# Graph attention loop: the ends of the segment scans turned by 32x32 blocks on VectorE instead of by TensorE

## The chip, the core and the metric

The kernel runs on one core of one Trainium2 chip. The metric is the device time of one execution in microseconds; several executions give a median. The core's engines are TensorE (PE in the profile, its weight loads PEld), VectorE (DVE), ScalarE (ACT), GpSimd (POOL) and SyncE (SP), which here only issues transfers. Each engine works through its own instructions in order; they wait for each other on semaphores.

## The reference

Two graph layers on 3125 nodes with 128 features and 53125 edges that are sorted by their target node. The first layer is attention with 8 heads of 16 features and a softmax over the edges of each target; the second is a degree-normalized sum. Only the first is touched:

```python
Q_t = Q[targets]; K_s = K[sources]; V_s = V[sources]
scores = jnp.sum(Q_t * K_s, axis=-1) * scale
scores = scores + (edge_features @ We + be)
max_s = jax.ops.segment_max(scores, targets, num_segments=n_nodes)
scores = scores - max_s[targets]
exp_s = jnp.exp(scores)
denom = jax.ops.segment_sum(exp_s, targets, num_segments=n_nodes) + 1e-10
probs = exp_s / denom[targets]
weighted_V = probs[:, :, None] * V_s
aggregated = jax.ops.segment_sum(weighted_V.reshape(n_edges, -1), targets, num_segments=n_nodes)
return aggregated @ Wo + bo
```

## The kernel before

A prologue normalizes the nodes and writes tables of queries and of keys with values to HBM. The attention loop then runs over 32 groups of 1664 edges. A group lies as 128 partitions x T = 13 edges, in the order of the edges: partition p holds 13 edges that follow each other, and partition p + 1 goes on. `step(g, b, ...)` exists once for each engine; b = g % 2 picks the buffer. A group's nodes are a window of 128 rows from the base of the group.

**Scores.** TensorE picks the query of each edge out of the window `qwin` with one-hot matrices `ST` (`query`, L1728) in four chunks of 4, 4, 4 and 1 of the 13 columns. VectorE multiplies each chunk with the gathered keys (L1040), sums by head (L1046), adds the bias (L1061): `sc`, 128 x 8 heads x 13.

**Segment maximum.** It is found by scans. `f1` is a running maximum forward along the 13 edges of a partition, with resets where the target changes (L1069). A segment can go on over many partitions, so the last column of `f1` is turned: TensorE transposes it to 8x128 (`turned_front`, L1735) and VectorE scans it along the partitions with the carry of the group before (`scan_partitions`, L1079 and L1080, into `c1`). TensorE turns `c1` back to 128x8 (L1766), VectorE adds it under a mask and takes the maximum (`backward`, L1086 and L1087), and scans backward (L1088, into `bx`). The same round follows in the other direction: TensorE turns the first column of `bx` (L1776), VectorE scans it backward over the partitions (`scan_partitions_back`, L1099, into `c2`) and forms the exponent of the carry's factor (`dfac`, L1103, L1104), TensorE turns `c2` back (L1778), and `shifted` (L1109 to L1111) gives `z`, the score less its maximum. ScalarE takes the exponential (L1555).

**Sums.** `weigh` (L1124) multiplies the values with the weights, and `window_sums` on TensorE adds them by node into `ps_r` with one-hot matrices `S` (L1747), one group later. In between it has the transposition of the next group's `f1` two columns before the end. Two small products (L1753, L1755) bring the sums of the group before into place in `ps_c`, for nodes that go on over the border.

**Nodes.** For the group before, VectorE takes these over (`carry`, L1130 to L1133), adds the new sums (`add_sums`, L1140) and divides (`average`, L1146 to L1148, into `agn`). In its queue `carry` stands between `scan_partitions` and `backward`, `add_sums` between `backward` and `set_idx`, and `average` behind `shifted`. TensorE transposes `agn` (L1783) and multiplies with the output weights (L1791, L1792). A step later VectorE adds the input rows (`new_rows`, L1157), which `settle` does in front of the last chunk's product, and SP stores them.

**Queues.** TensorE's order in a step is: query chunks 2 and 3; window sums of the group before; transposition of `c1`; the histogram of sources (L1772, 13 bf16 products); transposition of `bx`; transposition of `c2`; query chunk 0 of the next group; transposition of `agn`; bias and query chunk 1; output product; bias. VectorE's order is that of `step` below. SP's order in a turn is: `dloc` of the next group, edge attributes and `qwin` of this one, store of the new rows of two groups back, input rows. GpSimd gathers keys and values a group ahead, 13 indirect transfers in a row, with a few waits that spread them out (`keep_step`).

`Steps` counts VectorE's own instructions: `mark` adds one to a semaphore, `sync` waits for all marked so far, and `then` does both.

Of the kernel before, what the change touches and what calls it, by code (L numbers as in the profile page):

```python
# [57 lines left out]
TV = T - 2  # L58
# [34 lines left out]
NA = 11  # L93
# [47 lines left out]
def build(nc, x, src_t, dst_t, dst_before, dst_after, dst_first, dst_run, src_run, attr, wqkv, bqkv, we, be, wo, bo, w1t, b1,  # L141
# [14 lines left out]
    with ExitStack() as ctx:  # L156
# [82 lines left out]
        c1 = sb("c1", [H, 2, P + 1])  # L239
        c2 = sb("c2", [H, P + 1])  # L240
# [105 lines left out]
        p_v1 = ps_b[0:H, 128:256]  # L346
        p_c1 = ps_b[:, 256:256 + H]
        p_v2 = ps_b[0:H, 288:416]
        p_c2 = ps_b[:, 416:416 + H]
# [381 lines left out]
        def _(pool):  # L731
# [11 lines left out]
            def keep_step(g, t):  # L743

                if t == 0:
                    wait_apart(pool, s_qt, NCH * (g - 1) + 1, (s_pool0, 1))
                if t == 4:
                    wait_apart(pool, s_qt, NCH * g, (s_pool0, 1))
                if t == 8:
                    wait_apart(pool, s_cfT, g, (s_pool0, 1))  # L750
                if t == 11:
                    wait_apart(pool, s_cbT, g, (s_pool0, 1))
# [71 lines left out]
        def _(dve):  # L824
# [7 lines left out]
            pre.mark(V.memset(c1[:], BIG))  # L832
            pre.mark(V.memset(c2[:], BIG))
# [239 lines left out]

            def scan_partitions(g, b, st):

                dve.wait_ge(s_v1T, g + 1)
                if not (known(g) and g < 2):
                    dve.wait_ge(s_cfT, g - 1)
                st.mark(V.tensor_copy(c1[:, b, 0:1], c1[:, 1 - b, P:P + 1]))  # L1079
                V.tensor_tensor_scan(out=c1[:, b, 1:P + 1], data0=lines(g), data1=p_v1, initial=c1[:, 1 - b, P:P + 1],  # L1080
                                     op0=ALU.add, op1=ALU.max).then_inc(s_cf, 1)

            def backward(g, b, st):

                dve.wait_ge(s_cfT, g + 1)
                st.then(V.tensor_tensor(tmp8[:], mask8(fwd_mask, g), p_c1.unsqueeze(2).to_broadcast([P, H, T]), ALU.add))  # L1086
                st.then(V.tensor_tensor(f2[:], f1[:], tmp8[:], ALU.max))  # L1087
                V.tensor_tensor_scan(out=flat(bx)[:, ::-1], data0=reset8(bwd_reset8, g), data1=flat(f2)[:, ::-1],  # L1088
                                     initial=BIG, op0=ALU.add, op1=ALU.max).then_inc(s_v2, 1)
# [7 lines left out]
            def scan_partitions_back(g, b, st):  # L1097
                dve.wait_ge(s_v2T, g + 1)
                V.tensor_tensor_scan(out=c2[:, 0:P][:, ::-1], data0=lines(g + GROUPS), data1=p_v2[:, ::-1],  # L1099
                                     initial=BIG, op0=ALU.add, op1=ALU.max).then_inc(s_cb, 1)  # L1100
                dve.wait_ge(s_cb, g + 1)

                st.then(V.tensor_tensor(dfac[:], c1[:, b, 0:1], c2[:, 0:1], ALU.subtract))  # L1103
                V.tensor_scalar(dfac[:], dfac[:], 0.0, None, ALU.min).then_inc(s_dfac, 1)  # L1104

            def shifted(g, b, st):

                dve.wait_ge(s_cbT, g + 1)
                st.then(V.tensor_tensor(tmp8[:], mask8(bwd_mask, g), p_c2.unsqueeze(2).to_broadcast([P, H, T]), ALU.add))  # L1109
                st.then(V.tensor_tensor(tmp8[:], bx[:], tmp8[:], ALU.max))  # L1110
                V.tensor_tensor(z[:], sc[:], tmp8[:], ALU.subtract).then_inc(s_z, 1)  # L1111
# [63 lines left out]
            def step(g, b, edges=True, nodes=True, more=True, far=True, old=True):  # L1175
# [9 lines left out]
                if nodes:  # L1185
                    carry(g - 1, 1 - b, B)
                if edges:
                    backward(g, b, A)
                if nodes:
                    add_sums(g - 1, 1 - b, B)  # L1190
                if edges:
                    if far:
                        set_idx(g + 2, b, s_idx)
                    scan_partitions_back(g, b, A)
                    shifted(g, b, A)
                if nodes:
                    average(g - 1, 1 - b, B)
                    B.check(NB)
# [470 lines left out]
        def _(pe):  # L1669
# [62 lines left out]
            def turned_front(g):  # L1732

                pe.wait_ge(s_v1, g + 1)
                M.transpose(p_v1, f1[:, :, T - 1], ident[:]).then_inc(s_v1T, 1)  # L1735

            def window_sums(g, b, edges=True):
# [4 lines left out]
                for t in range(T):  # L1742
                    if t == TB:
                        pe.wait_ge(s_wv, 2 * g + 2)
                    if edges and t == TV:
                        turned_front(g + 1)
                    mm = M.matmul(ps_r[:, 0:C + 1], S[:, b, t, :], wv[:, t, :], start=(t == 0), stop=(t == T - 1))  # L1747
# [9 lines left out]
            def step(g, b, edges=True, nodes=True, more=True):  # L1757
# [4 lines left out]
                elif edges:  # L1762
                    turned_front(g)
                if edges:
                    wait_apart(pe, s_cf, g + 1, (s_part, 1))
                    M.transpose(p_c1, c1[:, b, 0:P], ident[0:H, 0:H]).then_inc(s_cfT, 1)  # L1766

# [7 lines left out]
                    pe.wait_ge(s_v2, g + 1)  # L1775
                    M.transpose(p_v2, bx[:, :, 0], ident[:]).then_inc(s_v2T, 1)  # L1776
                    wait_apart(pe, s_cb, g + 1, (s_part, 1))
                    M.transpose(p_c2, c2[:, 1:P + 1], ident[0:H, 0:H]).then_inc(s_cbT, 1)  # L1778
# [191 lines left out]
```

## Time and profile before

| | |
|---|---|
| median of 3 runs | 1029.56 us (1023.46 to 1030.98) |
| profiled execution | 1027.68 us, span 1025.1 us |
| PE busy | 828.9 us (81%) |
| DVE busy | 725.2 us (71%) |
| POOL busy | 613.6 us (60%) |
| ACT busy | 387.2 us (38%) |
| TensorE's granted clock, mean | 0.758 |
| attention loop | from about 60 to 715 us of the span |

The span runs from the first to the last instruction. Matmuls overlap with each other and their ends are modelled, so a busy TensorE is not one at its peak; what counts is which wait ends last. The granted clock is a share of 2.4 GHz; 0.50 is the level of 1.2 GHz.

### The profile page before, as it was taken

The page shows a single profiled execution, that of the slowest core. Times are in us where ns is not written, and L with a number is a line of the kernel's source. Part 1 is how long each engine was busy: PE and PEld are TensorE (multiplying, and loading weights), DVE is VectorE, ACT ScalarE, POOL GpSimd, SP SyncE. Part 2 cuts the span into 40 slices and gives each one's busy share as a digit, 9 for nine tenths or more (in the row PEclk, how much of TensorE's full clock was granted, in tenths as well). Part 3 has the DMA queues.
Part 4 walks back from the last instruction along what each step waited for, and adds up shares of the span by engine and source line. Part 5 has one row for each costly group of instructions (what it writes and reads, how often), then busy time and mean ns, then how long its engine had stood idle before and what let it go on. Part 6 is the DMA issues. An engine that isn't in the chain of part 4 may idle for free.

```text
span 1025.1 us, 19879 instructions
## 1 busy us (share of the span) xinstructions
PE 828.9 (81%) x4796; PEld 716.1 (70%) x4796; DVE 725.2 (71%) x2575; ACT 387.2 (38%) x1069; POOL 613.6 (60%) x597
## 2 busy tenths in 40 slices
PE   5449878987888789878887888796569899988983
PEld 2248867876778678867776777786448677776863
DVE  8747766677657766776577656775798877887853
ACT  3623233224322332233224322430666554655540
POOL 0277667667766676677666666660046667666662
PEclk9856676667666766676667666767679999999997
DMA  5894454445344544453435444530232222222221
GB/s 160 187 201 110 128 146 115 120 111 152 113 117 114 145 120 120 116 151 109 117 112 152 115 120 107 154 100 12 66 101 57 66 54 66 61 61 63 55 68 31
DMA packets 103350, 109.51 MB, mean 107 GB/s; under 512 B 36803, under 2 KB 81807, under 8 KB 103311
## 3 DMA queue, kind: packets, MB, share of 16 engines
q0 software_dynamic: 25600, 66.10, 23.7%
q1 hardware_dynamic: 77719, 43.07, 16.1%
q8 instruction: 11, 0.18, 0.1%
q14 instruction: 20, 0.16, 0.0%
HBM read 97.94 MB, written 11.16 MB: 106 GB/s over the span
## 4 chain that ended last, share of the span: by engine, by line
PE 36%; DMA 17%; issue 13%; POOL 12%; SPq 11%; DVE 8%; DVEq 1%; ACT 1%; POOLq 0%
PE ps_q L1728 18%; POOL kv L802 12%; DMA qwin<-q_tab 11%; PE ps_c L1712 6%; DMA kv<-hs_tab,idx 4%; SPq L561 3%; PE ps_f L1791 2%; PE ps_f L1792 2%; PE ps_c L1708 2%; SPq L575 1%; SPq L568 1%; DVE sc L1046 1%; SPq L597 1%; SPq L577 1%; SPq L589 1%
## 5 line engine op out<-in xcount | busy, mean ns | idle before, releaser
L763 POOL DMA_INDIRECT kv<-kv_tab,idx x416 | 442.5, 1064 | 246.0 <-issue 118.5
L1728 PE MATMUL ps_q<-qwin,ST 128*128 128x128 f32 x832 | 209.4, 435 | 65.5 <-DMA qwin<-q_tab 65.5
L802 POOL DMA_INDIRECT kv<-hs_tab,idx x176 | 170.9, 971 | 149.8 <-DMA hs_tab<-qkv 63.9
L1536 ACT ACTIVATE S<-iota,nloc 128x128 f32<-128x128 f32 x384 | 122.1, 389 | 314.7 <-PE ps_r L1747 314.4
L1728 PEld LDWEIGHTS ps_q<-qwin,ST 128*128 128x128 f32 x832 | 184.1, 327 | 68.8 <-issue 67.7
L1040 DVE TENSOR_TENSOR prod<-kv,ps_q 128x512 f32<-128x512 f32 (+1 forms) x128 | 74.6, 583 | 165.9 <-PE ps_q L1728 165.4
L1747 PE MATMUL ps_r<-wv,S 128*128 128x137 f32 x832 | 138.6, 331 | 0.0
L1747 PEld LDWEIGHTS ps_r<-wv,S 128*128 128x128 f32 x832 | 136.3, 244 | 0.2
L1880 PE MATMUL ps_r<-qkv,xt 128*128 128x128 f32 x800 | 92.0, 275 | 0.8 <-ACT xt L1638 0.8
L1880 PEld LDWEIGHTS ps_r<-qkv,xt 128*128 128x128 f32 x800 | 90.6, 192 | 1.1 <-issue 1.1
L1712 PEld LDWEIGHTS ps_c<-we,attr_s 128*128 128x128 f32 (+1 forms) x256 | 63.0, 321 | 26.7 <-DMA attr_s<-in_attr 19.0
L1712 PE MATMUL ps_c<-we,attr_s 128*128 128x32 f32 (+1 forms) x256 | 65.8, 378 | 18.8 <-DMA attr_s<-in_attr 18.8
L1627 ACT ACTIVATE S<-iota,rest_nloc 128x128 f32<-128x128 f32 x176 | 56.3, 388 | 53.3 <-PE ps_f L1872 53.3
L1046 DVE TENSOR_REDUCE sc<-prod 128x32 f32<-128x512 f32 (+1 forms) x128 | 71.3, 577 | 0.0
L1891 PE MATMUL ps_f<-kv,S 128*128 128x128 f32 x352 | 47.0, 294 | 27.6 <-DMA kv<-hs_tab,idx 27.6
L1436 DVE TENSOR_SCALAR ST<-bwd_reset 128x800 bf16<-128x800 f16 x128 | 56.4, 441 | 17.2 <-PE ps_q L1863 17.1
L1891 PEld LDWEIGHTS ps_f<-kv,S 128*128 128x128 f32 x352 | 44.3, 206 | 31.3 <-issue 20.1
L1124 DVE TENSOR_TENSOR wv<-kv,wv 128x1024 f32<-128x1024 f32 x64 | 62.5, 1019 | 0.5 <-ACT wv L1555 0.5
L1437 DVE TENSOR_SCALAR wv<-iota_b,bwd_reset 128x128 bf16<-128x128 bf16 x240 | 61.6, 257 | 0.0
L1539 ACT ACTIVATE S<-S 128x512 f32<-128x512 f32 x96 | 60.5, 630 | 3.0
L1772 PE MATMUL ps_f<-oh_lo,oh_hi 128*50 128x64 bf16 x416 | 56.6, 302 | 0.0
L1772 PEld LDWEIGHTS ps_f<-oh_lo,oh_hi 128*50 128x50 bf16 x416 | 48.9, 172 | 0.7
(263 smaller groups left out, 1190.8 us busy)
## 6 DMA issues: line engine op xcount, KB each, us to landing
dloc_b<-dloc_tab SPq DMA_DIRECT2D x32, 416.0 KB, 4.4
kv<-kv_tab,idx POOLq DMA_INDIRECT x416, 2.8
attr_s<-in_attr SPq DMA_DIRECT2D x32, 192.0 KB
kv<-hs_tab,idx POOLq DMA_INDIRECT x176
kv_tab<-qkv SPq DMA_DIRECT2D x4, 640.0 KB, 3.4
x_tab<-x SPq DMA_DIRECT2D x32, 64.5 KB
qwin<-q_tab SPq DMA_DIRECT2D x32, 64.0 KB, 3.9
xwin<-in_x SPq DMA_DIRECT2D x32, 64.0 KB
```

The lines of the kernel that those rows point to most:

```text
L763: pool.indirect_dma_start(out=kv[:, b, t, :], out_offset=None, in_=kv_tab, in_offset=bass.IndirectOffsetOnAxis(ap=idx[:, b, t:t + 1], axis ...
L802: pool.indirect_dma_start(out=kv[:, j, t, 0:D], out_offset=None, in_=hs_tab, in_offset=bass.IndirectOffsetOnAxis(ap=idx[:, j, t:t + 1], ax ...
L1040: V.tensor_tensor(prod[:, c % 2, 0:w, :], kv[:, b, t0:t1, 0:D], ps_q[c % 2][:, 0:w * D].rearrange("p (t d) -> p t d", d=D), ALU.mult).then ...
L1046: st.mark(V.tensor_reduce(sc[:, :, t0:t1].rearrange("p h t -> p t h"), prod[:, c % 2, 0:t1 - t0, :].rearrange("p t (h d) -> p t h d", d=DH ...
L1124: V.tensor_tensor(w4[:, t0:t1, :, 0:DH], kv[:, b, t0:t1, D:2 * D].rearrange("p t (h d) -> p t h d", d=DH), w4[:, t0:t1, :, DH:DH + 1].to_b ...
L1536: A.activation(S[:, b, t, :], iota[:], ACT.Abs, bias=nloc[:, g, t:t + 1] if known(g) else nloc[:, bass.ds(g, 1), t:t + 1].rearrange("p g t ...
L1712: mm = M.matmul(p_bias[:, 4 * H * k:4 * H * k + w], attr_s[0:r, b, k, :], we4[0:r, 0:w], start=False, stop=k == 3)
L1728: mm = M.matmul(ps_q[c % 2][:, (t - t0) * D:(t - t0 + 1) * D], ST[:, b, t, :], qwin[:, b, :], start=True, stop=True)
L1747: mm = M.matmul(ps_r[:, 0:C + 1], S[:, b, t, :], wv[:, t, :], start=(t == 0), stop=(t == T - 1))
L1772: mm = M.matmul(ps_f[0:HI, 3 * D:3 * D + LO], oh_hi[:, b, :, t], oh_lo[:, b, :, t], start=(t == 0), stop=(t == T - 1))
L1880: M.matmul(sums[0], counts[:, i, :], hs_t[:, i, :], start=(i == 0), stop=False)
L1891: M.matmul(sums[1], S[:, j, t, :], kv[:, j, t, 0:D], start=(t == 0), stop=False)
```

## The change

VectorE transposes by blocks of 32x32. The last column of `f1` is copied into the first 8 of 32 columns of a scratch tile (`ends`), and four block transpositions, one for each 32 partitions, lay it out as rows on partitions 0 to 31 (`ends_row`), of which 8 are used. The scan reads them there. `c1` and `c2` become tiles of 32 partitions, and four block transpositions turn them back into `starts`, one block of 32 partitions each. The scratch tile is `xn`, which the loop does not use otherwise. The four transposes of a group go from TensorE's queue, with their semaphores; `carry` and `add_sums` move behind `shifted`; GpSimd's waits for the transposes become waits for the scans.

```diff
--- before.py
+++ after.py
@@ -55,7 +55,6 @@
 HALF = 7
 TB = CH[2][0]
 LASTCUT = 3
-TV = T - 2
 
 
 class Steps:
@@ -90,7 +89,8 @@
     eng.wait_ge(sem, value)
 
 
-NA = 11
+NA = 29
+Q = 32
 NB = 5
 N1 = 17
 DG = GROUPS // 2
@@ -236,8 +236,11 @@
         f2 = sb("f2", [P, H, T])
         bx = sb("bx", [P, H, T])
         tmp8 = sb("tmp8", [P, H, T])
-        c1 = sb("c1", [H, 2, P + 1])
-        c2 = sb("c2", [H, P + 1])
+        c1t = sb("c1t", [Q, 2, P + 1])
+        c2t = sb("c2t", [Q, P + 1])
+        c1, c2 = c1t[0:H], c2t[0:H]
+        ends, starts = xn[:, 0, 0:Q], xn[:, 0, Q:2 * Q]
+        ends_row = xn[0:Q, 1, :]
         z = sb("z", [P, H, T])
         wv = sb("wv", [P, T, C + 1])
         dfac = sb("dfac", [H, 1])
@@ -343,10 +346,6 @@
         ps_c = pb("ps_c", [P, 512])
         ps_f = pb("ps_f", [P, 512])
         p_bias = ps_c[:, 384:384 + HT]
-        p_v1 = ps_b[0:H, 128:256]
-        p_c1 = ps_b[:, 256:256 + H]
-        p_v2 = ps_b[0:H, 288:416]
-        p_c2 = ps_b[:, 416:416 + H]
         p_rc = ps_c[:, 0:C + 1]
         p_fb = ps_c[:, 256:256 + H]
 
@@ -747,9 +746,9 @@
                 if t == 4:
                     wait_apart(pool, s_qt, NCH * g, (s_pool0, 1))
                 if t == 8:
-                    wait_apart(pool, s_cfT, g, (s_pool0, 1))
+                    wait_apart(pool, s_cf, g, (s_pool0, 1))
                 if t == 11:
-                    wait_apart(pool, s_cbT, g, (s_pool0, 1))
+                    wait_apart(pool, s_cb, g, (s_pool0, 1))
 
             def gather(g, b):
 
@@ -829,8 +828,8 @@
             for t in range(T):
                 pre.mark(V.memset(row0[:, :, t:t + 1], float(ROW0[t])))
             V.memset(zero_rows[:], 0.0).then_inc(s_zero, 1)
-            pre.mark(V.memset(c1[:], BIG))
-            pre.mark(V.memset(c2[:], BIG))
+            pre.mark(V.memset(c1t[:], BIG))
+            pre.mark(V.memset(c2t[:], BIG))
             pre.mark(V.memset(R[:], 0.0))
             pre.mark(V.memset(wv[:], 1.0))
 
@@ -1071,19 +1070,33 @@
                 if more:
                     source_one_hots(g + 1, 1 - b, (1,))
 
+            def to_row(st):
+
+                for k in range(0, P, Q):
+                    st.mark(V.transpose(ends_row[:, k:k + Q], ends[k:k + Q, :]))
+                st.sync()
+
+            def from_row(st, row):
+
+                for k in range(0, P, Q):
+                    st.mark(V.transpose(starts[k:k + Q, :], row[:, k:k + Q]))
+                st.sync()
+
             def scan_partitions(g, b, st):
 
-                dve.wait_ge(s_v1T, g + 1)
-                if not (known(g) and g < 2):
-                    dve.wait_ge(s_cfT, g - 1)
+                dve.wait_ge(s_v1, g + 1)
                 st.mark(V.tensor_copy(c1[:, b, 0:1], c1[:, 1 - b, P:P + 1]))
-                V.tensor_tensor_scan(out=c1[:, b, 1:P + 1], data0=lines(g), data1=p_v1, initial=c1[:, 1 - b, P:P + 1],
+                st.then(V.tensor_copy(ends[:, 0:H], f1[:, :, T - 1]))
+                to_row(st)
+                V.tensor_tensor_scan(out=c1[:, b, 1:P + 1], data0=lines(g), data1=ends_row[0:H, :], initial=c1[:, 1 - b, P:P + 1],
                                      op0=ALU.add, op1=ALU.max).then_inc(s_cf, 1)
 
             def backward(g, b, st):
 
-                dve.wait_ge(s_cfT, g + 1)
-                st.then(V.tensor_tensor(tmp8[:], mask8(fwd_mask, g), p_c1.unsqueeze(2).to_broadcast([P, H, T]), ALU.add))
+                dve.wait_ge(s_cf, g + 1)
+                from_row(st, c1t[:, b, 0:P])
+                st.then(V.tensor_tensor(tmp8[:], mask8(fwd_mask, g), starts[:, 0:H].unsqueeze(2).to_broadcast([P, H, T]),
+                                        ALU.add))
                 st.then(V.tensor_tensor(f2[:], f1[:], tmp8[:], ALU.max))
                 V.tensor_tensor_scan(out=flat(bx)[:, ::-1], data0=reset8(bwd_reset8, g), data1=flat(f2)[:, ::-1],
                                      initial=BIG, op0=ALU.add, op1=ALU.max).then_inc(s_v2, 1)
@@ -1095,8 +1108,10 @@
                 st.mark(V.tensor_scalar(isf[:], iota[0:H, :], col(ofirst[0:H], g), None, ALU.is_equal))
 
             def scan_partitions_back(g, b, st):
-                dve.wait_ge(s_v2T, g + 1)
-                V.tensor_tensor_scan(out=c2[:, 0:P][:, ::-1], data0=lines(g + GROUPS), data1=p_v2[:, ::-1],
+                dve.wait_ge(s_v2, g + 1)
+                st.then(V.tensor_copy(ends[:, 0:H], bx[:, :, 0]))
+                to_row(st)
+                V.tensor_tensor_scan(out=c2[:, 0:P][:, ::-1], data0=lines(g + GROUPS), data1=ends_row[0:H, ::-1],
                                      initial=BIG, op0=ALU.add, op1=ALU.max).then_inc(s_cb, 1)
                 dve.wait_ge(s_cb, g + 1)
 
@@ -1105,8 +1120,9 @@
 
             def shifted(g, b, st):
 
-                dve.wait_ge(s_cbT, g + 1)
-                st.then(V.tensor_tensor(tmp8[:], mask8(bwd_mask, g), p_c2.unsqueeze(2).to_broadcast([P, H, T]), ALU.add))
+                from_row(st, c2t[:, 1:P + 1])
+                st.then(V.tensor_tensor(tmp8[:], mask8(bwd_mask, g), starts[:, 0:H].unsqueeze(2).to_broadcast([P, H, T]),
+                                        ALU.add))
                 st.then(V.tensor_tensor(tmp8[:], bx[:], tmp8[:], ALU.max))
                 V.tensor_tensor(z[:], sc[:], tmp8[:], ALU.subtract).then_inc(s_z, 1)
 
@@ -1182,18 +1198,14 @@
                     settle(g, b, old)
                 if edges:
                     scan_partitions(g, b, A)
-                if nodes:
-                    carry(g - 1, 1 - b, B)
-                if edges:
                     backward(g, b, A)
-                if nodes:
-                    add_sums(g - 1, 1 - b, B)
-                if edges:
                     if far:
                         set_idx(g + 2, b, s_idx)
                     scan_partitions_back(g, b, A)
                     shifted(g, b, A)
                 if nodes:
+                    carry(g - 1, 1 - b, B)
+                    add_sums(g - 1, 1 - b, B)
                     average(g - 1, 1 - b, B)
                     B.check(NB)
                 if edges:
@@ -1729,11 +1741,6 @@
                                       start=True, stop=True)
                     mm.then_inc(s_qt, 1)
 
-            def turned_front(g):
-
-                pe.wait_ge(s_v1, g + 1)
-                M.transpose(p_v1, f1[:, :, T - 1], ident[:]).then_inc(s_v1T, 1)
-
             def window_sums(g, b, edges=True):
 
                 pe.wait_ge(s_wv, 2 * g + 1)
@@ -1742,8 +1749,6 @@
                 for t in range(T):
                     if t == TB:
                         pe.wait_ge(s_wv, 2 * g + 2)
-                    if edges and t == TV:
-                        turned_front(g + 1)
                     mm = M.matmul(ps_r[:, 0:C + 1], S[:, b, t, :], wv[:, t, :], start=(t == 0), stop=(t == T - 1))
                 mm.then_inc(s_agg, 1)
                 if not (known(g) and g == 0):
@@ -1759,12 +1764,7 @@
                     query(g, b, (2, 3))
                 if nodes:
                     window_sums(g - 1, 1 - b, edges)
-                elif edges:
-                    turned_front(g)
                 if edges:
-                    wait_apart(pe, s_cf, g + 1, (s_part, 1))
-                    M.transpose(p_c1, c1[:, b, 0:P], ident[0:H, 0:H]).then_inc(s_cfT, 1)
-
                     pe.wait_ge(s_oh, 2 * g + 2)
                     if not (known(g) and g == 0):
                         pe.wait_ge(s_od, g)
@@ -1772,10 +1772,6 @@
                         mm = M.matmul(ps_f[0:HI, 3 * D:3 * D + LO], oh_hi[:, b, :, t], oh_lo[:, b, :, t],
                                       start=(t == 0), stop=(t == T - 1))
                     mm.then_inc(s_hist, 1)
-                    pe.wait_ge(s_v2, g + 1)
-                    M.transpose(p_v2, bx[:, :, 0], ident[:]).then_inc(s_v2T, 1)
-                    wait_apart(pe, s_cb, g + 1, (s_part, 1))
-                    M.transpose(p_c2, c2[:, 1:P + 1], ident[0:H, 0:H]).then_inc(s_cbT, 1)
                 if edges and more:
                     query(g + 1, 1 - b, (0,))
                 if nodes:
```

## Rows read from the trace of the kernel before

**Rows 1.** The chain of waits, one period of the loop: start us, us, what

```profile
523.28 2.07 PE ps_q L1728 x8
525.35 0.21 PE ps_f L1783
...
533.49 0.10 DVE prod L1040
...
540.12 3.29 DMA qwin<-q_tab
...
543.66 2.07 PE ps_q L1728 x8
```

**Rows 2.** Waits from 114 to 668 us: total us, times, longest us

```profile
DVE prod L1040 <- PE ps_q L1728: 144.8, 69, 3.1
...
POOL kv L763 <- PE ps_q L1728: 79.0, 41, 2.9
...
PE ps_q L1728 <- DMA qwin<-q_tab: 63.0, 27, 3.3
```

**Rows 3.** Timeline, all engines: first and last of 28 pairs `agn`, L1783

```profile
111.73 0.36 DVE L1148 TENSOR_TENSOR agn<-R,rden 128x128 f32<-128x128 f32 x1
...
114.47 0.42 PE L1783 MATMUL ps_f<-ident,agn 128*128 128x128 f32 x1
...
665.77 0.29 DVE L1148 TENSOR_TENSOR agn<-R,rden 128x128 f32<-128x128 f32 x1
...
668.33 0.42 PE L1783 MATMUL ps_f<-ident,agn 128*128 128x128 f32 x1
```

**Rows 4.** Timeline of VectorE, the scans of one group; in brackets idle before

```profile
537.06 0.62 DVE L1010 TENSOR_TENSOR oh_lo<-lo_f,rep_hi 128x832 bf16<-128x832 bf16 x1
...
537.67 0.46 DVE L1080 TENSOR_TENSOR_SCAN c<-line,c,ps_b 8x128 f32<-8x128 f32 x1
538.53 0.17 DVE L1130 TENSOR_SCALAR fb<-ps_c 128x8 f32<-128x8 f32 x1 [0.40 <-PE ps_c L1755]
...
538.79 0.30 DVE L1133 TENSOR_TENSOR R<-ps_c,fb 128x136 f32<-128x136 f32 x1
...
539.68 0.37 DVE L1088 TENSOR_TENSOR_SCAN bx<-bwd_reset,f 128x104 f32<-128x104 f32 x1
...
540.64 0.41 DVE L1099 TENSOR_TENSOR_SCAN c<-line,ps_b 8x128 f32<-8x128 f32 x1 [0.15 <-PE ps_b L1776]
...
541.51 0.26 DVE L1109 TENSOR_TENSOR tmp<-bwd_mask,ps_b 128x104 f32<-128x104 f32 x1
...
542.73 0.29 DVE L1148 TENSOR_TENSOR agn<-R,rden 128x128 f32<-128x128 f32 x1
```

**Rows 5.** Timeline of VectorE ahead of the loop, small instructions

```profile
39.94 0.17 DVE L950 TENSOR_TENSOR ofirst<-first_f,base_f 128x32 f32<-128x32 f32 x1
...
41.74 0.27 DVE L959 CAST part_rows<-ps_b 32x128 bf16<-32x128 f32 x1
42.04 0.28 DVE L960 CAST part_rows<-ps_b 32x128 bf16<-32x128 f32 x1
42.35 0.59 DVE L961 TENSOR_TENSOR fwd_mask<-dst_i,before_i 128x416 f32<-128x416 int32 x1
...
44.40 0.29 DVE L978 TENSOR_SCALAR shift<-imj,delta 128x128 f32<-128x128 f32 x1
44.60 0.28 DVE L982 TENSOR_TENSOR S<-dloc,iota 128x128 f32<-128x128 f32 x1
```

**Rows 6.** Timeline of TensorE, the transposition of `agn` at the loop's ends

```profile
94.24 0.33 PE L1783 MATMUL ps_f<-ident,agn 128*128 128x128 f32 x1 [0.51 <-DVE agn L1148]
...
686.04 0.48 PE L1783 MATMUL ps_f<-ident,agn 128*128 128x128 f32 x1
...
703.46 0.48 PE L1783 MATMUL ps_f<-ident,agn 128*128 128x128 f32 x1 [1.61 <-DVE agn L1148]
```

**Rows 7.** Busy time by stretch; behind POOL's: granted clock, DMA share, GB/s

```profile
543.60:553.80 10.20, 10.14 (x41) 9.10 (x42) 4.99 (x10) 2.07 (x6) 6.90 (x6) 0.50 0.31 90
```

## The prediction

> **What bounds the kernel now.** The change touches the attention loop alone, so I read the chain of waits inside it first. It repeats every 20.4 us [rows 1]: TensorE's four query chunks start when the window of queries (`qwin`) has landed (523.28); when chunk 2 has ended VectorE multiplies (533.49) and adds the node rows two groups back; SP stores them and, behind its other loads of the turn, issues the next `qwin` (540.12), which is used at 543.66. VectorE's scans and the transposes that TensorE makes for them are not on that chain. The table of waits says the same: in the steady stretch TensorE waits for `qwin` 27 times, 63.0 us, so 2.3 us a group; VectorE waits 144.8 us for query chunks, 5.4 a group, and GpSimd 79.0 us for them, 2.9 a group [rows 2]. So nothing that the edit takes from TensorE shortens the loop as it stands.
>
> The question is how far the scans are from that chain. They feed it at one place: the transposition of `agn` (L1783), which stands in TensorE's queue right behind query chunk 0, with chunks 1 to 3 behind it. In the steady stretch `agn` is ready 2.38 us before L1783 starts in the first pair of rows and 2.27 us in the last; over all 28 groups between them the slack runs from 1.9 to 3.5 and its mean is 2.55 us [rows 3]. This is the cover. If `agn` comes later than that, TensorE stalls with three query chunks queued behind, the product and new rows of that step are as late, and SP's chain as well: both circles shift together, nothing is won back, and the stall is paid again in each group.
>
> **The change part by part.** From TensorE go four transposes a group (two of 128x8 in, two of 8x128). They are worth nothing: behind the histogram TensorE idles until `qwin` anyway [rows 1, 2].
>
> On VectorE I count from the start of `oh_lo` to the end of `agn`: before it is 543.02 - 537.06 = 5.96 us [rows 4] (mean of 28 groups 5.99). Segment by segment, with D for one 32x32 transposition and 4D + 0.09 for a set of four with a dependent 0.03 between each (why, below):
> - in front of the first partition scan: one copy of 128x8 more, 0.16 + 0.03 (the 128x8 row at 538.53 has 0.17): +0.19.
> - partition scan to backward scan: 539.68 - 537.67 = 2.01 before, which held a wait for TensorE, `carry` and two dependent steps; after, the scan 0.46 + 0.03 and the two steps of 0.30: 1.09, thus -0.92.
> - backward scan to the next mask addition: 541.51 - 539.68 = 1.83 before; after 0.41 for the backward scan (the index copy hides in it), 0.19 for the second copy, 0.44 for the scan, 0.25 for the two carry factors: 1.29, thus -0.54.
> - `carry` and `add_sums` now stand in a row behind `z`: 0.27, 0.33 and 0.33 (the multiplication at 538.79 is 0.30 long): +0.93. Before they filled gaps between dependent instructions.
>
> These sum to -0.34. The four sets add 4 x (4D + 0.09 + 0.03) = 16D + 0.48. So `agn` comes later by x = 16D + 0.14.
>
> D is not in the trace. From below it is an ordinary instruction of 32 columns, 0.17 us; from above one of 128 columns, 0.28 us (0.27 to 0.29) [rows 5]. The two differ by 0.10 for 96 columns, thus 0.035 for 32. A block transposition has to take 32 columns in before it gives 32 out, so I take one more pass of 32: D = 0.21.
>
> By the Trainium skill (VectorE: DVE Perf Modes, "The three transpose paths") a 128x128 bf16 transposition on VectorE takes 311 ns. No row here shows one; scaled down by the 0.10 us it would be an estimate of 0.21 us as well.
>
> Spacing matters as much as D. Independent instructions on the same partitions start before the one in front has ended: 44.40 and 44.60 lie 0.20 apart, and the first is 0.29 long. The only pair on different blocks of partitions did not: the copy to partitions 32 to 63 at 42.04 starts 0.03 after the end (42.01) of the one to partitions 0 to 31, and the instruction at 42.35, back on partition 0, again 0.03 after an end [rows 5]. Each transposition of a set reads (`to_row`) or writes (`from_row`) another block of 32 partitions, so I space them D + 0.03, not D - 0.08.
>
> This is also a rule of the Trainium skill (VectorE: DVE Perf Modes, "Two Vector instructions with no wait between them"): an instruction whose input or output starts in another quadrant than the last one's is held until all earlier ones have finished. The trace agrees at 42.04 and 42.35. It speaks against this change; without it the sum would be that of the second rival.
>
> With D = 0.21, x = 3.50. TensorE needs some 0.04 us from the end of `agn` to L1783 in the rows where it waited. In 28 steady groups: 28 x (3.50 + 0.04 - 2.55) = 27.7 us. Three groups have no cover: L1783 waited for `agn` already at 94.24 (0.51) and 703.46 (1.61), and at 686.04 it starts 0.06 after `agn` ended, because that `qwin` came early [rows 6]. There x counts whole, less what VectorE waited for the first transposition inside the window sums (0.3 to 0.7 us): 2.9 + 3.6 + 3.2 = 9.7, say 10 us. Nothing else is added: query products of the next group start later on VectorE, but its 5.4 us of waiting for chunks cover that, and GpSimd has its 2.9 us [rows 2]. The gathers' third and fourth waits now end with the scans themselves, about as early as before; the weighting (`wv`) is 3.5 us later, and the gather that reuses its buffer started well behind it.
>
> Sum: 27.7 + 10 = 38 us, 1027.7 + 38 = 1066 for the profiled execution (span 1025.1, time 1027.68). That execution lies 0.2% under the median of the three runs, 1029.56; the prediction for the median is 1067. TensorE's clock changes nothing in it: from chunk 0 to the product it is granted 0.50, the 1.2 GHz level, before [rows 7] and, since TensorE idles no less in front of it, after.
>
> **The rivals.**
> - *Cheaper or dearer block.* D = 0.17 gives x = 2.86, stalls only in groups with little slack: about 12 us, ends 8, so 1048. D = 0.28 gives x = 4.62: 28 x 2.11 = 59 and 13, so 1100. These are the edges of the forecast's own case.
> - *The blocks overlap*, D - 0.08 apart, as in the pair at 44.40 [rows 5]. A set is then 4D - 0.24, x = 16D - 1.18 = 2.2: within the slack nearly everywhere, 2 us steady and 6 at the ends, +8: 1037, within 1%. For it speaks that same-partition instructions do overlap; against it the three rows at 41.74 to 42.35. Were every block even cheaper, x would fall under the slack and nothing but the ends would be left.
> - *TensorE's clock turns it faster.* TensorE's circle behind L1783 is 8.1 us at 0.50 (525.35 to the product at 533.49) [rows 1, 7]. With the next `qwin` landing ahead of need TensorE would idle less before chunk 0; if the clock then stayed at 2.4 GHz into the queries, each microsecond of them would shrink by up to half. To beat before by over 1% this must give back 38 + 10 us, 1.7 us in each of 28 groups, so 3.4 us of the 8.1 have to run at the full clock; at 5 us of them the loop would come to about 1067 - 70 = 997. Against it: there is idle time before L1783 in the new loop too, now on both sides of chunk 0, and the clock is at 0.50 from the chunk's start on [rows 7].
> - *The stall is paid once.* If the groups ran with a reserve in SP's circle that took up a single shift, only the ends and one stall would remain, +11: 1041, at the edge of 1%. Against it: new rows come out of the same step that TensorE delays, so SP has no reserve.
>
> **How the numbers follow.** The forecast's case (held blocks, D of 0.17 to 0.28, 1048 to 1100) gets 66%; overlapping blocks 16%; the stall paid once 7%; a faster loop by the clock 6%; 5% is left for a dearer block or a wait that I don't see. The likeliest time is 1067. The range takes in the second rival and ends a little below the dear edge: 1036 to 1092. A change within 1% can hardly be told from none in this kernel, whose three runs lie 0.7% apart. Faster by over 1% 0.06, within 1% 0.19 (the overlap, most of it, and part of the stall paid once), slower 0.75.
>
> **What would show it.** Sixteen transpositions a group of about 0.21 us, starting 0.24 apart; `oh_lo` to the end of `agn` 9.5 us; L1783 waiting for `agn` about 1 us in nearly every group, and the wait for `qwin` in front of chunk 0 as much shorter or standing beside it; a period near 21.5 us; VectorE's waits for the scans' transposes gone. It is wrong if the blocks start under 0.15 us apart, if L1783 follows chunk 0 without a wait, or if the granted clock in the query chunks is over 0.50.

## The result

The changed kernel is slower.

| | before | after |
|---|---|---|
| median | 1029.05 us (1023.46 to 1030.98, 10 runs) | 1081.33 us (1079.78 to 1083.75, 9 runs) |
| ratio after / before | | 1.0514, 95% interval 1.0496 to 1.0532 |
| profiled execution | 1027.68 us, span 1025.1 | 1080.03 us, span 1077.9 |
| PE busy | 828.9 us | 811.9 us |
| DVE busy | 725.2 us | 839.4 us |

The forecast was 1067 with a range of 1036 to 1092. The chain of work that ended last, in part 4 of each profile page, has VectorE now where it had the `qwin` transfer and SP before (shares of the span by engine and by line). First the kernel before:

```profile
PE 36%; DMA 17%; issue 13%; POOL 12%; SPq 11%; DVE 8%; DVEq 1%; ACT 1%; POOLq 0%
PE ps_q L1728 18%; POOL kv L802 12%; DMA qwin<-q_tab 11%; PE ps_c L1712 6%; DMA kv<-hs_tab,idx 4%; SPq L561 3%; PE ps_f L1791 2%; PE ps_f L1792 2%; PE ps_c L1708 2%; SPq L575 1%; SPq L568 1%; DVE sc L1046 1%; SPq L597 1%; SPq L577 1%; SPq L589 1%
```

and the changed kernel:

```profile
DVE 34%; PE 26%; issue 17%; POOL 13%; DMA 6%; SPq 1%; DVEq 1%; ACT 1%; POOLq 0%; ACTq 0%
POOL kv L801 13%; PE ps_q L1740 11%; PE ps_c L1724 5%; DVE xn L1076 4%; DVE xn L1082 4%; DMA kv<-hs_tab,idx 4%; DVE sc L1045 2%; PE ps_f L1787 2%; PE ps_f L1788 2%; PE ps_c L1720 2%; DVE c1t L1091 1%; PE ps_f L1779 1%; DVE c2t L1114 1%; DVE prod L1039 1%; DVE f L1068 1%
```

The block transpositions themselves (`xn`, L1076 and L1082) stand on it with 4% each. The timeline of TensorE in the changed kernel, one group (start, us, operation, count; in brackets idle before and what ended it):

```profile
534.31 2.07 PE L1740 MATMUL ps_q<-qwin,ST 128*128 128x128 f32 x8 [3.90 <-DMA qwin<-q_tab]
537.42 0.47 PE L1779 MATMUL ps_f<-ident,agn 128*128 128x128 f32 x1 [1.03 <-DVE agn L1164]
...
555.67 2.07 PE L1740 MATMUL ps_q<-qwin,ST 128*128 128x128 f32 x8 [3.94 <-DMA qwin<-q_tab]
559.51 0.47 PE L1779 MATMUL ps_f<-ident,agn 128*128 128x128 f32 x1 [1.76 <-DVE agn L1164]
```

L1779 is the transposition of `agn`, L1783 before. In [rows 3] `agn` was ready 2.4 and 2.3 us ahead of it; now it starts 0.06 us after the end of `agn` in each of 28 groups: it waits for it behind query chunk 0. The wait for `qwin` in front of chunk 0 still stands there, even longer. The waits between 114 and 700 us show both (total us, times, longest us):

```profile
PE ps_q L1740 <- DMA qwin<-q_tab: 96.5, 27, 4.8
...
POOL kv L762 <- DVE wv L1140: 70.1, 27, 2.8
...
PE ps_f L1779 <- DVE agn L1164: 40.7, 27, 2.8
```

The first was 63.0 us in [rows 2] and is the largest of the three, yet it costs nothing now, as the runs with SP ahead show below.

VectorE's row in the changed kernel, one group from `oh_lo` to `agn` (timeline; x4 are the four blocks of a set), against [rows 4]:

```profile
549.47 0.60 DVE L1009 TENSOR_TENSOR oh_lo<-lo_f,rep_hi 128x832 bf16<-128x832 bf16 x1
...
550.04 0.26 DVE L1089 COPY xn<-f 128x8 f32<-128x8 f32 x1
550.33 0.90 DVE L1076 STREAM_TRANSPOSE xn<-xn 32x32 f32<-32x32 f32 x4
551.38 0.47 DVE L1091 TENSOR_TENSOR_SCAN c1t<-line,c1t,xn 8x128 f32<-8x128 f32 x1
551.88 0.90 DVE L1082 STREAM_TRANSPOSE xn<-c1t 32x32 f32<-32x32 f32 x4
552.93 0.27 DVE L1098 TENSOR_TENSOR tmp<-fwd_mask,xn 128x104 f32<-128x104 f32 x1
553.23 0.27 DVE L1100 TENSOR_TENSOR f<-f,tmp 128x104 f32<-128x104 f32 x1
553.62 0.37 DVE L1101 TENSOR_TENSOR_SCAN bx<-bwd_reset,f 128x104 f32<-128x104 f32 x1
...
554.03 0.17 DVE L1112 COPY xn<-bx 128x8 f32<-128x8 f32 x1
554.23 0.89 DVE L1076 STREAM_TRANSPOSE xn<-xn 32x32 f32<-32x32 f32 x4
555.29 0.41 DVE L1114 TENSOR_TENSOR_SCAN c2t<-line,xn 8x128 f32<-8x128 f32 x1 [0.16 <-DVE xn L1076]
...
555.99 0.89 DVE L1082 STREAM_TRANSPOSE xn<-c2t 32x32 f32<-32x32 f32 x4
...
559.15 0.29 DVE L1164 TENSOR_TENSOR agn<-R,rden 128x128 f32<-128x128 f32 x1
```

From the start of `oh_lo` to the end of `agn` it is 559.44 - 549.47 = 9.97 us (mean of 28 groups 10.0) where it was 5.96 (mean 6.0). A set of four takes 0.90 us. L1779 starts 559.51 - 537.42 = 22.09 us apart here. The period of a run is this distance, averaged over the 27 steady groups of its profiled execution: 22.07 us in the changed kernel, 20.51 before.

**Where the 52.8 us of span lie**, from the starts of the `agn` transposition in both traces:

- up to the first of the 28 steady ones (114.47 before, 118.32 after): +3.85.
- 27 periods, 114.47 to 668.33 before and 118.32 to 714.09 after: 595.77 - 553.86 = +41.9, 1.55 a group.
- the next one (686.04, after 735.87): +4.1, the one behind it (703.46, after 756.50): +3.2, the rest of the program -0.2.

### The profile page after: what moved, and what is told of

The parts are those of the page before. It is cut to its first block, busy times and chain, and to the rows that moved or that the text cites. A ratio compares the mean times of both kernels' runs of the same rounds, so it can differ in the third digit from the quotient of the medians.

```text
span 1077.9 us, 20261 instructions
## 1 busy us (share of the span) xinstructions
PE 811.9 (75%) x4668; PEld 704.5 (65%) x4668; DVE 839.4 (78%) x3151; ACT 390.1 (36%) x1069; POOL 592.1 (55%) x597
## 4 chain that ended last, share of the span: by engine, by line
DVE 34%; PE 26%; issue 17%; POOL 13%; DMA 6%; SPq 1%; DVEq 1%; ACT 1%; POOLq 0%; ACTq 0%
POOL kv L801 13%; PE ps_q L1740 11%; PE ps_c L1724 5%; DVE xn L1076 4%; DVE xn L1082 4%; DMA kv<-hs_tab,idx 4%; DVE sc L1045 2%; PE ps_f L1787 2%; PE ps_f L1788 2%; PE ps_c L1720 2%; DVE c1t L1091 1%; PE ps_f L1779 1%; DVE c2t L1114 1%; DVE prod L1039 1%; DVE f L1068 1%
## 5 line engine op out<-in xcount | busy, mean ns | idle before, releaser
L762 POOL DMA_INDIRECT kv<-kv_tab,idx x416 | 421.6, 1013 | 312.8 <-issue 107.3
L1740 PE MATMUL ps_q<-qwin,ST 128*128 128x128 f32 x832 | 205.1, 428 | 110.9 <-DMA qwin<-q_tab 101.1
L1740 PEld LDWEIGHTS ps_q<-qwin,ST 128*128 128x128 f32 x832 | 180.1, 320 | 119.0 <-issue 116.3
L1779 PE MATMUL ps_f<-ident,agn 128*128 128x128 f32 x32 | 15.0, 470 | 58.1 <-DVE agn L1164 58.1
L1076 DVE STREAM_TRANSPOSE xn<-xn 32x32 f32<-32x32 f32 x256 | 51.3, 200 | 8.2
```

The lines of the kernel that those rows point to most:

```text
L762: pool.indirect_dma_start(out=kv[:, b, t, :], out_offset=None, in_=kv_tab, in_offset=bass.IndirectOffsetOnAxis(ap=idx[:, b, t:t + 1], axis ...
L1076: st.mark(V.transpose(ends_row[:, k:k + Q], ends[k:k + Q, :]))
L1740: mm = M.matmul(ps_q[c % 2][:, (t - t0) * D:(t - t0 + 1) * D], ST[:, b, t, :], qwin[:, b, :], start=True, stop=True)
```

## The experiments

Each is given with its median and its ratio to runs of the kernel before on the same chip.

**`agn` early.** The kernel after; only the order of VectorE's step changes:

```diff
                 if edges:
                     scan_partitions(g, b, A)
+                if nodes:
+                    carry(g - 1, 1 - b, B)
+                    add_sums(g - 1, 1 - b, B)
+                    average(g - 1, 1 - b, B)
+                    B.check(NB)
+                if edges:
                     backward(g, b, A)
...
                     shifted(g, b, A)
-                if nodes:
-                    carry(g - 1, 1 - b, B)
-                    add_sums(g - 1, 1 - b, B)
-                    average(g - 1, 1 - b, B)
-                    B.check(NB)
```

> The changed kernel with carry, add_sums and average moved up, right behind the first partition scan; all 16 block transpositions stay, and the weighting (wv) is as late as in the changed kernel. Theory (the way to agn is what bounds): agn is ready some 5 us earlier, L1779-like transposition of agn waits no more, the loop falls back to the circle through SP and qwin, period 20.5 us instead of 22.1, time 1028 to 1040. Rival 1 (VectorE's sum of work per group bounds): still 22 us, about 1080. Rival 2 (GpSimd's gathers, which wait for wv, bound): wv is not earlier, so about 1080 too.

Measured: 1031.8 us, ratio 1.0053 (1.0033 to 1.0073). Of the 5.1% that the change cost only 0.5% is left, with 16 block transpositions a group still there and `wv` still late. Its waits from 114 to 650 us:

```profile
PE ps_q L1741 <- DMA qwin<-q_tab: 89.1, 27, 4.7
...
POOL kv L762 <- DVE wv L1140: 44.0, 25, 1.8
```

A wait for `agn` is not among the seven longest, and the loop's period is 20.25 us. GpSimd still waits for `wv`, and it costs nothing. Both rivals, VectorE's sum of work and the late gathers, fall.

**SP one turn ahead**, in the kernel before and in the kernel after:

```diff
                     load_edges(g, b)
-                    store_nodes(g - 2, b)
-                    load_nodes(g, b)
+                    if not (known(g) and g < 3):
+                        store_nodes(g - 3, 1 - b)
+                        load_nodes(g - 1, 1 - b)
```

(with the first turns written out and the last stores and load behind the loop).

> The kernel before, with SP's store of the new rows and its load of input rows put one turn later, so that the load of qwin is issued ahead of the wait for new rows. Theory (before, the circle new rows, SP, qwin bounds, and the circle through agn lies 2.5 us under it): the wait for qwin goes, the period falls from 20.5 us to about 18.0 to 18.4, time 955 to 975. Rival (the wait for qwin only covers another one, GpSimd's gathers or TensorE's own work): under 1% faster, 1020 or more.

> The changed kernel with the same order of SP. Theory (after, the circle through agn bounds and qwin comes in time): no change, 1076 to 1084; the first query chunk starts earlier and TensorE waits as much longer for agn. Rival (the changed kernel is still held by SP's circle, longer because its parts are later): it falls by 30 us or more.

Measured on the kernel before: 965.1 us, ratio 0.9383 (0.9357 to 0.9410), period 18.25. On the kernel after: 1081.6 us, ratio 1.0522 (1.0499 to 1.0544), the same as without it, period 22.06. The timeline of TensorE, first in the kernel after with SP ahead:

```profile
531.78 1.16 PE L1745 MATMUL ps_q<-qwin,ST 128*128 128x128 f32 x8
538.42 0.47 PE L1784 MATMUL ps_f<-ident,agn 128*128 128x128 f32 x1 [5.48 <-DVE agn L1169]
```

and in the kernel before with SP ahead:

```profile
529.18 0.19 PE L1783 MATMUL ps_b<-ident,c 8*128 8x8 f32 x1 [0.72 <-DVE c L1104]
529.52 1.15 PE L1733 MATMUL ps_q<-qwin,ST 128*128 128x128 f32 x8
531.11 0.47 PE L1788 MATMUL ps_f<-ident,agn 128*128 128x128 f32 x1 [0.44 <-DVE agn L1153]
```

In both, chunk 0 runs at once behind the work in front of it. After, the wait merely moves from `qwin` to `agn`, 5.48 us here; so `qwin` was no bound any more. The circle over SP, 20.5 us before, and the one over `agn`, 22.1 us after, are thus both shown. Before, with SP ahead, the loop falls by 2.3 us, near the cover of 2.55 us that the prediction read from [rows 3], but `agn` alone doesn't hold it there. All waits of TensorE in its steady stretch, 27 groups (total us, times, longest us), are

```profile
PE ps_b L1783 <- DVE c L1104: 19.3, 27, 0.7
PE ps_f L1788 <- DVE agn L1153: 5.6, 14, 0.5
PE ps_b L1740 <- DVE f L1074: 4.8, 11, 0.6
```

TensorE is busy 460.0 of the 492.7 us of this stretch, 17.0 of 18.25 us a group; it waits 0.7 us a group for the second scan's result (`c`, whose transposition is L1783) and for `agn` in half of the groups only. The way over `agn` and TensorE's own queue, with the scans' transposes in it, lie together at 18.3 us.

**Blocks on one row of partitions.** The kernel after with the same 16 instructions, all on partitions 0 to 31:

```diff
-                    st.mark(V.transpose(ends_row[:, k:k + Q], ends[k:k + Q, :]))
+                    st.mark(V.transpose(ends_row[:, k:k + Q], ends[0:Q, :]))
...
-                    st.mark(V.transpose(starts[k:k + Q, :], row[:, k:k + Q]))
+                    st.mark(V.transpose(xn[0:Q, 2 + k // Q, 0:Q], row[:, k:k + Q]))
```

> The changed kernel with every block transposition reading and writing partitions 0 to 31 (other columns for each), so that the segment maxima are not those of the data: the same 16 instructions of the same size, but no change of partitions between them. Theory (blocks on another 32 partitions start only when the one before has ended): starts 0.12 us apart instead of 0.235, agn 16 x 0.115 x 3/4 = 1.4 us earlier, the stall of 1.55 us nearly gone, time 1036 to 1045. Rival (a 32x32 transposition takes 0.235 us of the engine wherever it lies): 1078 to 1084.

Measured: 1033.9 us, ratio 1.0062 (1.0041 to 1.0084). The timeline of VectorE:

```profile
538.18 0.48 DVE L1076 STREAM_TRANSPOSE xn<-xn 32x32 f32<-32x32 f32 x4
538.81 0.47 DVE L1091 TENSOR_TENSOR_SCAN c1t<-line,c1t,xn 8x128 f32<-8x128 f32 x1 [0.15 <-DVE xn L1076]
539.31 0.48 DVE L1082 STREAM_TRANSPOSE xn<-c1t 32x32 f32<-32x32 f32 x4
```

Four blocks take 0.48 us where they took 0.90: with 0.156 us for one (the median of its line) the starts lie (0.48 - 0.156) / 3 = 0.11 us apart, and (0.90 - 0.20) / 3 = 0.23 in the changed kernel. `agn` comes after 8.3 us instead of 10.0, so 1.7 us earlier where 1.4 were expected, and the time lies 2 us under the range given. All but 7 us of the loss of 52 go. The rival, 0.235 us for a block wherever it lies, falls. That each block waits for the one in front makes 1.7 of the 4.0 us by which `agn` is late; since the first 2.5 us are free, most of the loss goes with these 1.7.

**The forward round alone by VectorE**: the kernel after with TensorE's transposes of `bx` and `c2` and their waits put back as they were before, thus 8 blocks a group.

```diff
-                st.then(V.tensor_copy(ends[:, 0:H], bx[:, :, 0]))
-                to_row(st)
+                dve.wait_ge(s_v2T, g + 1)
...
-                from_row(st, c2t[:, 1:P + 1])
+                dve.wait_ge(s_cbT, g + 1)
```

> The changed kernel with only the forward round turned by VectorE (8 block transpositions and one copy a group); the backward round is turned by TensorE as before. carry and add_sums stay behind z. Theory (a delay of agn under its cover of 2.55 us is free): half the blocks bring agn some 2.1 us later than before, so the steady groups stall hardly at all and only the ends pay, 1031 to 1040. Rival (each block costs its time in every group): half of the whole loss of 52, so 1050 to 1056.

Measured: 1035.8 us, ratio 1.0083 (1.0057 to 1.0109), period 20.64. `agn` is 2.4 us later than before (8.45 for 6.01): just about the cover. Half of the work costs 17% of the loss (8.8 of 52 us), so the price is not in proportion to the blocks.

**The moved sums alone**, in the kernel before:

```diff
-                if nodes:
-                    carry(g - 1, 1 - b, B)
                 if edges:
                     backward(g, b, A)
-                if nodes:
-                    add_sums(g - 1, 1 - b, B)
...
                     shifted(g, b, A)
                 if nodes:
+                    carry(g - 1, 1 - b, B)
+                    add_sums(g - 1, 1 - b, B)
```

> The kernel before, its scans turned by TensorE as ever, with carry and add_sums alone moved behind z. Theory: agn is later by 0.3 to 0.9 us, under the cover, so within 1% of before, 1026 to 1033. Rival (the move itself costs, since VectorE then stands idle for TensorE's transposes): 1040 or more.

Measured: 1028.8 us, ratio 1.0016 (0.9995 to 1.0037). `agn` is 1.2 us later than before (7.17 for 6.01), more than the 0.3 to 0.9 expected, and under the cover it is free, as expected.

**The sums put back**, in the kernel after: the edit of the run before, undone there.

> The changed kernel with carry and add_sums put back between the scans; all transpositions on VectorE. Theory (agn is behind its cover by 1.55 us a group, and every part of VectorE's row in front of it counts): agn comes 0.5 to 0.9 us earlier, the loss falls by 28 times that, to 1055 to 1068. Rival (the move is free in the changed kernel as well): 1079 to 1084.

Measured: 1070.3 us, ratio 1.0413 (1.0378 to 1.0448). `agn` comes after 9.65 instead of 9.99, so 0.34 us earlier, less than expected, and the time is 2 us over the range I gave. The size follows: 28 x 0.34 = 10 of the 11 us that it gained. The same move is worth 0 in the kernel before and 11 us here.

**Both edits on the kernel before** (SP ahead and `agn` early).

> The kernel before with SP's order one turn ahead and carry, add_sums and average right behind the first partition scan. Theory: with qwin in time the circle through agn bounds at 18.3 us; with agn early it goes too, and what is left is TensorE's own 17.6 us of work a group or the way over z and wv: 17.6 to 18.2 us, time 945 to 965. Rival (TensorE waits elsewhere for the scans, which are later by the moved work): 965 to 985, no better than the order of SP alone.

Measured: 995.5 us, ratio 0.9684 (0.9651 to 0.9717). That is 30 us worse than SP's order alone, and outside of both expectations; the period is 19.31. TensorE's timeline:

```profile
532.10 1.77 PE L1774 MATMUL ps_f<-oh_lo,oh_hi 128*50 128x64 bf16 x13
534.86 0.28 PE L1778 MATMUL ps_b<-ident,bx 128*8 128x128 f32 x1 [0.99 <-DVE bx L1093]
535.85 0.24 PE L1780 MATMUL ps_b<-ident,c 8*128 8x8 f32 x1 [0.72 <-DVE c L1104]
536.16 2.07 PE L1730 MATMUL ps_q<-qwin,ST 128*128 128x128 f32 x8
```

With `agn` in front the scans come later, and their transposes stand in TensorE's queue ahead of the query chunks, with `qwin` long there. The wait for `bx`, 0.97 us a group, is new, and the period is 1.06 us longer than with SP's order alone. I had taken the transposes for free since `qwin` was later; once it isn't, they hold the queries back.

**Both edits on the kernel after.**

> The changed kernel with SP's order one turn ahead and carry, add_sums and average right behind the first partition scan: both of the circles that held the loop before and after are out of the way. Theory (VectorE's row is the next bound: from the product of chunk 2 over scans, wv and the next product of chunk 0, 17.1 us in the run with agn early, and 2.1 us of TensorE's chunk 2): period 19.2 to 19.5 us, time 985 to 1000; no better than the same two edits on the kernel before (995.5), since VectorE carries 3.6 us more. Rival (there TensorE's transposes, for which it waited 0.99 and 0.72 us in front of the queries, were the bound, and without them the loop falls to TensorE's own 17.6 us): 945 to 965.

Measured: 1004.8 us, ratio 0.9786 (0.9756 to 0.9817), 5 us over the range; the rival is far off. The timeline of TensorE:

```profile
528.64 0.79 PE L1793 MATMUL ps_f<-bo_s,ones_row 1*128 1x128 f32 x2 [3.07 <-ACT agT L1563]
...
531.77 2.50 PE L1746 MATMUL ps_q<-qwin,ST 128*128 128x128 f32 x10 [0.83 <-DVE prod L1044]
```

and all waits of VectorE from 114 to 640 us (total us, times, longest us):

```profile
DVE wv L1145 <- ACT wv L1573: 12.2, 27, 0.5
DVE c2t L1119 <- DVE xn L1081: 4.1, 25, 0.2
DVE c1t L1096 <- DVE xn L1081: 2.0, 13, 0.2
```

In this table VectorE no longer waits for TensorE; the only other engine that holds it is ScalarE, with the exponential, 0.45 us a group. VectorE is busy 451.6 of 505.6 us (26 periods), and its page has 44% of the chain on VectorE and 4% on TensorE. So VectorE's own row bounds the loop, at 19.42 us. TensorE's waits are slack: 3.07 us because ScalarE's copy of the turned `agn` stands behind the exponential of `z` in its queue, and 0.83 us for VectorE's product of chunk 0.

**A query chunk between the transposes**: the kernel before with SP ahead, and

```diff
                     M.transpose(p_v2, bx[:, :, 0], ident[:]).then_inc(s_v2T, 1)
+                    if more:
+                        query(g + 1, 1 - b, (0,))
                     wait_apart(pe, s_cb, g + 1, (s_part, 1))
                     M.transpose(p_c2, c2[:, 1:P + 1], ident[0:H, 0:H]).then_inc(s_cbT, 1)
-                if edges and more:
-                    query(g + 1, 1 - b, (0,))
```

> The kernel before with SP's order one turn ahead, and in TensorE's queue the first query chunk put between the transpositions of bx and c2, where it waits 0.72 us. Theory (TensorE's queue and the way to agn bound at 18.26 us, 965): the wait is filled, the scans get 0.3 to 0.4 us longer because c2's transposition comes later, L1783's way with them: 955 to 968, at best 1% under the run with SP's order alone. Rival (the later c2 costs in each group what the chunk takes, 1.2 us): 975 to 1000.

Measured: 949.4 us (943.3 to 954.7), ratio 0.9266 (0.9227 to 0.9304), the fastest of all, and under the range that I gave. The period is 17.58 us. The timeline of TensorE:

```profile
529.56 1.15 PE L1733 MATMUL ps_q<-qwin,ST 128*128 128x128 f32 x8
530.65 0.22 PE L1785 MATMUL ps_b<-ident,c 8*128 8x8 f32 x1
532.56 0.48 PE L1788 MATMUL ps_f<-ident,agn 128*128 128x128 f32 x1 [1.69 <-DVE agn L1153]
```

Chunk 0 fills the wait. `agn` (6.50 us after `oh_lo`, 6.14 in the run with SP ahead alone) is 0.36 us later, as expected, TensorE waits for it in every group, 1.8 us, and still the period is 0.7 us shorter. The filled wait is not the reason; TensorE's clock is. Two groups, each from the transposition of `agn` to the end of chunk 1 (busy time by engine; in front of the last two numbers the granted clock):

```profile
496.42:498.77 2.35, 2.35 (x15) 1.90 (x16) 2.35 (x6) 1.95 (x6) 1.74 (x3) 0.92 0.44 128
513.36:517.30 3.94, 3.94 (x15) 3.31 (x15) 3.94 (x8) 2.08 (x6) 3.02 (x4) 0.50 0.37 101
```

The same work takes 2.35 us in one and 3.94 in the other. In 20 of the 28 steady groups the transposition of `agn` takes 0.33 us, and their periods are 17.04 us on average; in the other 8 it takes 0.47 us, the clock is at 0.50 through chunk 1, and the mean period is 18.80, longer than the 18.25 with SP ahead alone, where the clock in this stretch is at 0.50 to 0.53 in every group. Going by these groups, the edit would rather cost without the clock. What raised the clock is open: in both kinds of group TensorE had run chunk 0 at 2.4 GHz and then stood idle for 1.6 to 2.0 us. The mean granted clock is 0.818, against 0.772 with SP ahead alone.

## Why the prediction was right

*What bounds before: right.* Period 20.5 us over new rows, SP and `qwin`; taking it away gave 6.2%. The next bound lay 2.3 us under it, where the prediction read a cover of 2.55; that these two agree is in part luck, since TensorE's own queue holds the loop there as much as `agn`.

*TensorE's transposes are worth nothing: right here*, by the change itself: TensorE idles 3.9 us in front of chunk 0. It holds only while `qwin` is late (the run with both edits on the kernel before).

*D and the spacing: right.* D was put at 0.21 and is 0.20; the starts were put 0.24 apart and lie 0.23 apart. The reason given for D, one more pass of 32 columns over the 0.17 us of an ordinary instruction, is not shown: with all blocks on one row of partitions one is recorded with 0.156 us, so this number was in part luck. The run with the blocks on one row of partitions shows the cause of the spacing that was argued from [rows 5]: 0.11 apart there.

*The delay of `agn`: too small.* x was 3.50, measured 9.97 - 5.96 = 4.0. This is the term that was mis-sized. Between the end of a set and the instruction behind it I counted 0.03 us, as between ordinary instructions. In the loop it is 0.15, 0.14, 0.16 and 0.12 (medians; 551.38 - 551.23 and 555.29 - 555.12 above are two of them), in sum 0.45 more than counted. It isn't a property of the block transposition. In the first groups, whose group number is fixed in the program, the same scan starts 0.04 us behind the same set:

```profile
131.00 0.89 DVE L1076 STREAM_TRANSPOSE xn<-xn 32x32 f32<-32x32 f32 x4
131.93 0.47 DVE L1091 TENSOR_TENSOR_SCAN c1t<-line,c1t,xn 8x128 f32<-8x128 bf16 x1
```

and in the loop an ordinary pair has the long gap as well: L1101 starts at 553.62, 0.12 behind the end of L1100. What the loop adds is an operation of VectorE's sequencer on registers (the operand's place there depends on the group number), recorded for this scan from 153.7 us on and not in the groups ahead (count, ns min/median/max, first and last start):

```profile
L1091 DVEq FUSED_REGOPS  x26: 57/60/64, 153.7 to 705.9; - x26
```

It lies between the end of the set and the start of the scan, so it comes after the wait and isn't hidden. Between dependent instructions of VectorE in the attention loop the gaps of this trace are 0.03 to 0.04 us without such an operation and 0.12 to 0.17 with one. The same gap in front of L1101 was not counted either, 0.09. The first 128x8 copy takes 0.26 or 0.30 instead of 0.16, another 0.1, and the sets are 0.03 shorter each, -0.12.

*The stall in each group: right in kind.* L1779 waits in all 28, nothing is won back. 28 x (4.0 + 0.06 - 2.55) = 42.3 us; for 27 periods that is 40.8, and 41.9 were measured. With x = 3.50 it had been 27.7: nearly all of the 14 us between forecast and result come from this one term. The ends were put at 10 us and are 3.85 + 4.1 + 3.2 = 11.2, with the first steady group in it.

*The clock: right.* The changed kernel's busy time by stretch, from `agn`'s transposition to the product of chunk 2 (in front of the last two numbers the granted clock), against [rows 7]:

```profile
537.40:545.80 8.40, 8.38 (x33) 7.44 (x34) 5.36 (x10) 2.07 (x6) 5.04 (x5) 0.50 0.29 80
```

It is at 0.50, the 1.2 GHz level, all through. The faster rival needed 3.4 us of it at the full clock and had none. The mechanism exists all the same: it is what made the run with a query chunk between the transposes fast. *The overlap* is refuted by the blocks' starts, *the stall paid once* by the period of 22.07 us.

What the prediction missed without harm: GpSimd now waits 70.1 us for `wv`, though I had written that its gather starts well behind. The run with `agn` early keeps 44.0 us of that and is back at 1032.

## What to carry to other kernels

Before work is added to an engine that is off the critical chain, look for the one place where it feeds that chain and measure the cover there, instruction by instruction: 2.5 us were free here, and each tenth of a microsecond beyond them was paid in all 28 groups. A wait that is large in the table may cost nothing, and a small one behind it all; to tell them apart take the large one away, as SP's order did. If something has to be turned on VectorE, let the result that others wait for go ahead of it: with `agn` first the same 16 transpositions cost 0.5%.

## What the runs showed of the hardware

In a row of 32x32 f32 block transpositions on VectorE that changes the 32 partitions it reads or writes, each takes 0.20 us and they start 0.23 us apart; in a row that stays on the same ones each takes 0.16 and they start 0.11 apart. That agrees with the rule of the Trainium skill quoted in the prediction (VectorE: DVE Perf Modes, "Two Vector instructions with no wait between them"). An instruction that waits for VectorE's own result starts 0.03 us behind it when nothing else stands in between, and 0.12 to 0.16 us behind it when its sequencer has a register operation to do after the wait, behind a block transposition (L1091) as behind an ordinary instruction (L1101).
